# A graph network with four LSTM levels: two chunks out of phase, and a last layer computed from x and h

## The edit

The loop, its stage list and the segments go. Each engine gets a list of tokens of its own (`kind/chunk.what`, with PSUM banks behind a colon on TensorE), and waits are derived from the lists. Two chunks, an even and an odd one, have cells, gates and hidden states each; a unit of the recurrence now covers all 16 batches (levels 2 and 3 in two units of windows, level 4 in one of 512 columns instead of two of 256). The last layer starts from `u = xt + h` with d on the partitions, a transposed x being loaded from a new input; one product per batch with centred weights gives the centred row and three weighted ones (`w`), ScalarE takes the sum of squares and scales by the inverse deviation while it copies them out (`sq`, `ev`), and two fp32 matmuls per quad of batches apply the triangles, a third the bias (`a`). VectorE adds the diagonal part, takes the second sum of squares and scales (`rr`, `vv`, `ss`, `o`); GpSimd makes both inverse deviations, a quad at a time (`ra`, `rb`).

```diff
-TURN = [
-    ("L", 1, 0, 0, 0), ("T", 0, 8), ("eT", 0, 8), ("H", 1, 0, 0, 0), ("stats1", 0, 2),
...
-                    with eng.Fori(0, seg.turns) as n:
-                        for k, stage in enumerate(seg.stages):
-                            run(seg, n, k, stage)
...
+ORDER = {
...
+    "PE": """
...
+        x/5.410:2306 r/5.410 a/2.2:2 w/3.0:5 w/3.1:3 gz/6.1:01 w/3.2:4 x/5.420:7620 r/5.420 gh/6.1:67 w/3.3:2
+        a/2.3:1 w/3.4:0 w/3.5:6 w/3.6:7 w/3.7:5 x/5.430:3412 r/5.430 a/3.0:3 w/3.8:0 w/3.9:4 w/3.a:1 w/3.b:2
...
+GSLOTS = 2
+QUAD = 4
...
+def units(level):
+    return 4 if level == 1 else 1 if level == 4 else 2
...
+        gs = room[:, :].rearrange("t (q b k d) -> t q b k d", q=GSLOTS, b=QUAD, k=4)
...
+                elif kind == "w":
...
+                    nc.tensor.matmul(ps[:, bank, :], u_hi[:, :, b], hi, start=True, stop=False)
+                    nc.tensor.matmul(ps[:, bank, D:4 * D], u_hi[:, :, b], lo, start=False, stop=False)
+                    nc.tensor.matmul(ps[:, bank, :], u_lo[:, :, b], hi, start=False,
+                                     stop=True).then_inc(S["w_sums"], 1)
+                elif kind == "a":
...
+                    nc.tensor.matmul(o, part_r[:, :], bl_parts[:, :].unsqueeze(1).broadcast_to([128, QUAD, D]),
+                                     start=True, stop=False)
+                    nc.tensor.matmul(o, adj3[:, 1, :], gs[:, slot, :, 2, :], start=False, stop=False)
+                    nc.tensor.matmul(o, adj3[:, 2, :], gs[:, slot, :, 3, :], start=False,
+                                     stop=True).then_inc(S["a_sums"], 1)
...
+                elif kind == "sq":
...
+                    nc.scalar.activation(junk_act[:, b % (2 * QUAD), :], ps[:, BANKS["w", c, what][0], 0:D], ACT.Square,
+                                         scale=D ** -0.5, accum_out=ssq1[:, b:b + 1]).then_inc(S["ssq1_ready"], 1)
+                elif kind == "ev":
...
+                    need("rstd1_ready", ("ra", c, str(q)))
...
+                        need("a_sums", ("a", c0, str(q0)))
+                        need("r_ready", ("rr", c0, str(q0)))
+                    nc.scalar.activation(gs[:, slot, b % QUAD, :, :].rearrange("t k d -> t (k d)"),
+                                         ps[:, BANKS["w", c, what][0], :], ACT.Copy,
+                                         scale=rstd1[:, b:b + 1]).then_inc(S["g_ready"], 1)
...
+                elif kind == "u":
...
+                    nc.vector.tensor_tensor(out=xt[:, :, some], in0=xt[:, :, some], in1=h32[c % STREAMS][:, :, some],
+                                            op=ALU.add).then_inc(S["u_sum"], 1)
...
+                elif kind == "rr":
...
+                    nc.vector.scalar_tensor_tensor(out=v[:, some, :], in0=gs[:, slot, :, 1, :], scalar=adj_diag[:, 0:1],
+                                                   in1=gs[:, slot, :, 0, :], op0=ALU.mult,
+                                                   op1=ALU.add).then_inc(S["r_ready"], 1)
...
+                elif kind == "ss":
...
+                        last = nc.vector.tensor_tensor_reduce(out=junk_dve[:, b % (2 * QUAD), :], in0=v[:, b, :], in1=v[:, b, :],
+                                                              scale=1.0 / D, scalar=0.0, op0=ALU.mult, op1=ALU.add,
+                                                              accum_out=ssq2[:, b:b + 1])
...
+                elif kind == "o":
...
+                    nc.vector.tensor_tensor(out=v[:, some, :], in0=v[:, some, :],
+                                            in1=rstd2[:, some].unsqueeze(2).broadcast_to([T, QUAD, D]),
+                                            op=ALU.mult).then_inc(S["out_ready"], 1)
```

More of the change, by code:

```diff
@@ L103 @@
-EPILOGUE = [
[12 rows of a table removed]
[L116 to L171, removed]
-}
@@ L191 @@
[L191 to L205, removed]
-            self.through.append(dict(now))
-        self.per_turn = {n: now[n] - self.start[n] for n in NAMES}
-        self.banks, self.users = {}, [[] for _ in range(8)]
-        at = 0
-        for skip in range(8):
-            at = 0
-            for stage in stages:
-                if stage[0] == "pad":
-                    at += skip
-                elif stage[0] in BANKS:
-                    at += (aligned(stage) and at % 2) + banks_of(stage)
-            if at % 8 == 0 or ("pad",) not in stages:
-                break
-        at = 0
-        for k, stage in enumerate(stages):
-            if stage[0] == "pad":
-                at += skip
-            if stage[0] not in BANKS:
-                continue
-            n = banks_of(stage)
-            at += aligned(stage) and at % 2
-            self.banks[k] = [(at + j) % 8 for j in range(n)]
-            for j, bank in enumerate(self.banks[k]):
-                self.users[bank].append((k, j))
-            at += n
-    def end(self):
-        return {n: self.start[n] + self.turns * self.per_turn[n] for n in NAMES}
-    def read(self, k, j):
-        kind, *of = self.stages[k]
-        name, by = READ_BY[kind], k if kind == "L" else self.stages.index(("e" + kind, *of))
-        return name, self.through[by][name] - adds(self.stages[by])[name] + 1 + (j if kind == "L" else j // 2)
-    def last_reads(self, bank):
-        if not self.users[bank]:
-            return {}
-        name, at = self.read(*self.users[bank][-1])
-        return {name: self.start[name] + self.per_turn[name] - at}
-    def free(self, k, j):
-        bank = self.banks[k][j]
-        turn = self.users[bank].index((k, j))
-        if turn:
-            return [self.read(*self.users[bank][turn - 1])]
-        waits = {}
-        for seg in ([self.before] if self.before else []) + ([self] if self.turns > 1 else []):
-            for name, short in seg.last_reads(bank).items():
-                waits[name] = min(short, waits.get(name, short))
-        return [(name, self.start[name] - short) for name, short in sorted(waits.items())]
@@ new lines, in parse, with gates_of @@
+def parse(text):
+    tokens, banks = [], {}
+    for word in text.split():
+        name, _, at = word.partition(":")
+        kind, _, of = name.partition("/")
+        chunk, _, what = of.partition(".")
+        token = (kind, int(chunk) if chunk else None, what)
+        tokens.append(token)
+        banks[token] = [int(b) for b in at]
+    return tokens, banks
+TOKENS = {engine: parse(text)[0] for engine, text in ORDER.items()}
+BANKS = parse(ORDER["PE"])[1]
+def gates_of(what):
+    return (GG, GI, GO) if what[1] == "0" else (GG, GI, GF, GO)
@@ new lines, in signals @@
+def signals(kind, what):
+    if kind in ("x", "r"):
+        n = len(gates_of(what))
+        return {"gates": 0 if kind == "x" and n == 4 else n}
+    if kind == "c":
+        return {"c_ready": 1, "fc_ready": 0 if what[1] == "0" else 1}
+    if kind == "h":
+        return {"h_new": 1} if what == "430" else {"h_new": 1, "h_hi_done": 1, "h_done": 1}
+    if kind == "xg":
+        return {f"xg_loaded{what}": 16}
+    if kind == "st":
+        return {f"stored{int(what[0], 16) // QUAD}": 16}
+    if kind == "ld" and what in "234":
+        return {f"lstm_loaded{what}": 32}
+    return {
[13 rows of a table added]
+               "post": {"post_loaded": 32}}.get(what),
+    }[kind]
@@ new lines, in cumulate @@
+def cumulate():
+    count, totals = {}, {}
+    for tokens in TOKENS.values():
+        for token in tokens:
+            count[token] = {}
+            for name, n in signals(token[0], token[2]).items():
+                totals[name] = totals.get(name, 0) + n
+                count[token][name] = totals[name]
+    return count, totals
+COUNT, TOTALS = cumulate()
+def units(level):
+    return 4 if level == 1 else 1 if level == 4 else 2
+UNITS = [f"{p}{s}{u}" for p in range(1, LEVELS + 1) for s in range(p) for u in range(units(p))]
@@ new lines, in slot_of, with cell_of, earlier, before @@
+def slot_of(what):
+    return UNITS.index(what) % 2
+def cell_of(what):
+    return int(what[2]) % 2
+def earlier(chunk, what, same):
+    k = UNITS.index(what)
+    for j in range(k - 1, -1, -1):
+        if same(UNITS[j]) == same(what):
+            return chunk, UNITS[j]
+    for j in range(len(UNITS) - 1, -1, -1):
+        if same(UNITS[j]) == same(what):
+            return chunk - STREAMS, UNITS[j]
+def before(what):
+    p, _, u = (int(d) for d in what)
+    return {2: [f"10{u}", f"10{u + 2}"], 3: ["210", "211"][:u + 1], 4: ["320", "321"]}[p]
@@ new lines, in reader, with last_users @@
+def reader(token, j):
+    kind, chunk, what = token
+    if kind in ("x", "r"):
+        return ("act", chunk, what + GATE_NAMES[gates_of(what)[j]]), "acts"
+    by, name = {"gz": ("ez", "z_ready"), "gh": ("eh", "h1_ready"), "gy": ("ey", "y_ready"),
+                "gk": ("el", "h2_ready"), "w": ("ev", "g_ready"), "b0": ("bb", "bias_made"),
+                "b1": ("bc", "bias_made"), "wp": ("ws", "post_made")}.get(kind, ("vv", "v_ready"))
+    return (by, chunk, what), name
+def last_users():
```

(338 more changed lines are left out.)

843 lines of the change are left out of this document (367 added, 476 removed), and 52 rows, old and new, of tables (EPILOGUE, TURN, n).

## The computation

```python
def L0(x, adj, ...):
    h = relu(einsum('ts,bsh->bth', adj, x @ Wg0 + bg0))
    h = relu(einsum('ts,bsh->bth', adj, h @ Wg1 + bg1))
    for p in range(1, 5):                        # windows of p nodes
        nw = T // p
        wins = h[:, :nw * p, :].reshape(B * nw, p, H)
        last = lstm_last(Wih[p-1], Whh[p-1], bih[p-1], bhh[p-1], wins)
        h = h.at[:, arange(nw) * p + (p - 1), :].set(last)
    return h

def L1(x, W, adj, bias):
    h = einsum('bjf,kfo->kbjo', x, W)
    return diag(adj) @ h[0] + triu(adj, 1) @ h[1] + tril(adj, -1) @ h[2] + bias

x = layernorm(x + L0(x, adj, ...))
x = layernorm(x + L1(x, W, adj, bias))
```

## Where the time went without the edit

| | |
|---|---|
| median of 3 runs | 818.37 us (818.36 to 818.78) |
| profiled execution | 817.86 us, span 816.1 us |
| PE busy | 760.7 us (93%) |
| PEld (weight loads) busy | 592.2 us (73%) |
| DVE busy | 643.7 us (79%) |
| ACT busy | 558.9 us (68%) |
| POOL busy | 54.5 us (7%) |
| mean granted TensorE clock | 0.977 |

### Its profile

One profiled execution on the slowest core, in us unless ns is written; L12 is line 12 of the kernel. 1 busy time (PEld: TensorE's weight loads), 2 busy tenths in 40 slices (PEclk: granted clock), 3 DMA queues, 4 the chain that ended last, 5 costly groups with the idle time before them and its releaser, 6 DMA issues.

```text
span 816.1 us, 15758 instructions
## 1 busy us (share of the span) xinstructions
PE 760.7 (93%) x5280; PEld 592.2 (73%) x5280; DVE 643.7 (79%) x1507; ACT 558.9 (68%) x1153; POOL 54.5 (7%) x32
## 2 busy tenths in 40 slices
PE   8998999998999979999799997999999999699956
PEld 6655975797568965789657896478975798368856
DVE  3687798875988768887688776897798878877786
ACT  1865677657686576856768576775787659694744
POOL 0000001010010101001010010100101000100122
PEclk9999999999999999999999999999999999999969
DMA  7200020001200012000120001200020001100011
GB/s 223 103 1 1 2 104 1 1 2 53 104 0 0 0 52 103 0 0 0 52 103 0 0 0 53 103 0 0 0 104 1 1 2 53 53 0 2 1 52 52
DMA packets 7256, 28.23 MB, mean 35 GB/s; under 512 B 1057, under 2 KB 1953, under 8 KB 5281
## 3 DMA queue, kind: packets, MB, share of 16 engines
q1 hardware_dynamic: 7200, 27.61, 9.4%
HBM read 19.22 MB, written 8.39 MB: 34 GB/s over the span
## 4 chain that ended last, share of the span: by engine, by line
PE 57%; DVE 23%; ACT 10%; issue 8%; DMA 1%; POOL 1%; DVEq 0%; SPq 0%; POOLq 0%; ACTq 0%
PE ps L902 10%; PE ps L928 6%; PE ps L929 6%; PE ps L930 6%; ACT gate L549 5%; PE ps L940 4%; PE ps L942 4%; PE ps L941 4%; DVE h_new L780 4%; PE ps L867 3%; PE ps L858 3%; PE ps L890 3%; PE ps L892 3%; PE ps L891 3%; DVE cell L759 3%
## 5 line engine op out<-in xcount | busy, mean ns | idle before, releaser
L549 ACT ACTIVATE gate<-ps,gate_bias 128x256 f32<-128x256 f32 (+2 forms) x624 | 304.3, 562 | 61.5 <-PE ps L942 29.9
L557 ACT ACTIVATE tanh_c<-cell 128x256 f32<-128x256 f32 (+2 forms) x176 | 90.1, 512 | 127.3 <-DVE cell L759 66.6
L928 PE MATMUL ps<-h_hi,wih_hi 128*128 128x256 f16 (+2 forms) x528 | 163.7, 310 | 12.1 <-DVE h_lo L789 10.2
L929 PE MATMUL ps<-h_lo,wih_hi 128*128 128x256 f16 (+2 forms) x528 | 162.9, 309 | 0.0
L930 PE MATMUL ps<-h_hi,wih_lo 128*128 128x256 f16 (+2 forms) x528 | 162.8, 308 | 0.0
L780 DVE TENSOR_TENSOR h_new<-gate,tanh_c 128x256 f32<-128x256 f32 (+2 forms) x176 | 95.3, 542 | 62.3 <-ACT tanh_c L557 61.7
L940 PE MATMUL ps<-prev_hi,whh_hi 128*128 128x256 f16 (+2 forms) x384 | 115.9, 302 | 5.7 <-DVE prev_lo L789 5.7
L941 PE MATMUL ps<-prev_lo,whh_hi 128*128 128x256 f16 (+2 forms) x384 | 115.8, 301 | 0.0
L942 PE MATMUL ps<-prev_hi,whh_lo 128*128 128x256 f16 (+2 forms) x384 | 115.8, 301 | 0.0
L502 POOL TENSOR_TENSOR rstd<-var,minus_half 128x16 f32<-128x16 f32 (+1 forms) x22 | 53.0, 2409 | 755.8 <-DVE var L630 755.8
L902 PE MATMUL ps<-wl_sb,zk 128*128 128x128 f32 x768 | 89.5, 275 | 0.0
(11 more groups left out here) (83 smaller groups left out, 1260.3 us busy)
## 6 DMA issues: line engine op xcount, KB each, us to landing
xg<-x SPq DMA_DIRECT2D x16, 512.0 KB, 4.7
xr<-x SPq DMA_DIRECT2D x8, 1024.0 KB, 6.6
out<-v SPq DMA_DIRECT2D x7, 1024.0 KB, 4.8
wih_sb<-w_ih SPq DMA_DIRECT2D x4, 256.0 KB, 5.8
whh_sb<-w_hh SPq DMA_DIRECT2D x3, 256.0 KB, 7.1
out<-v SPq DMA_DIRECT2D x1, 512.0 KB, 2.6
out<-v SPq DMA_DIRECT2D x2, 256.0 KB, 2.0
wl_sb<-w_l SPq DMA_DIRECT2D x1, 192.0 KB, 5.7
```

What stands on the lines that cost most here:

```text
L549: nc.scalar.activation(gate[unit][g][:, 0:w], ps[:, seg.banks[k][j], 0:w], ACT.Tanh if g == GG else ACT.Sigmoid, bias=gate_bias[:, p - 1, ...
L557: nc.scalar.activation(tanh_c[unit][:, 0:w], cell[unit][:, 0:w], ACT.Tanh).then_inc(S["tanhc"], 1)
L928: nc.tensor.matmul(o, w_hi[:, g, :], x_hi, start=True, stop=False)
L929: nc.tensor.matmul(o, w_hi[:, g, :], x_lo, start=False, stop=False)
```

## Expected

The prediction took TensorE to bound the kernel in its steady turns. Off 818 us came 19 for columns, 18 for the loop, 7 for the clock and 5 for the end: 769 us, range 748 to 798 us.

## On the chip

Run time went down by 8.6%.

| | before | after |
|---|---|---|
| median of 4 runs | 818.37 us | 748.24 us (747.46 to 748.96) |
| ratio, 95% interval | | 0.9142 [0.9127, 0.9158] |
| profiled execution, span | 817.86, 816.1 us | 747.46, 745.7 us |
| PE busy, idle in the span | 760.7, 55.4 us | 728.7, 17.0 us |
| DVE, ACT, POOL busy | 643.7, 558.9, 54.5 us | 592.9, 507.0, 110.2 us |

The kernel is 70 us faster, 8.6%. Of the 70.4 us between the spans, 32.0 us are TensorE work and 38.4 us TensorE idle time.

The account below looks back on a forecast made before the run.

Parts of the forecast that it names:

- The loop: At the loop's four returns: VectorE's 18.5 us pauses vanish unrolled, 18 us; granted clock rises from 0.98 to 1.00, 7 us.
- The last layer's columns: TensorE's matmuls and transposes in the last layer: 1.33 us a batch falls to 1.18, 19 us over 128 batches.
- VectorE and ScalarE don't become the bound: Both lose normalisation passes and small level-4 instructions, so neither was expected to become the bound; no time given.
- No gap but the loop's return, and 5 us for the end: TensorE bounds steady turns, busy 91.68 of 92 us in one; the end, 41 us with 25 busy, gains 5 us.
- The strongest rival: GpSimd's 2.4 us step stalls TensorE once in each of 32 quads: 77 us back, 846 us; chance of slower 0.09.

## Review

### Why the prediction was right, and where it was short

The forecast was 769 us, 49 us less than before, in a range of 748 to 798 us; 748.24 us came, 70 us less. That the range still holds it is luck: it lies 0.24 us inside, and two of the four runs lie below 748 us. The direction and the bound held: TensorE was busy 93% of the span before and 98% after. The sum was too small by 21 us, mainly because it gave only 5 us, for the end alone, to the waits of the first turn, the last turn and the end, where 17 us were to be had.

**The loop, put at 18 us of waits and 7 us of clock: held.** The kernel before with its loop merely written out took 794.8 us, 24.3 us less than 819.1 us. TensorE's idle time fell by 18.1 us. The forecast had taken VectorE's 18.5 us of pauses for this; TensorE's own waits at the four returns were 16.5 us, and the rest fell elsewhere. TensorE's busy time fell by 6.7 us with the same matmuls. After each return's pause it had run at a granted clock of 0.50, the lower level, 1.2 GHz: 12.3 us of matmuls in all, which full speed, if it halves them, an estimate, shortens by 6.1 us.

**The last layer's columns, put at 19 us: nearly held.** A batch now costs TensorE 1.21 us, where the forecast had 1.18. By start-to-start times of the trace before, the old layer cost 0.54 us for the products with the adjacencies, 0.67 us for those with the weights and 0.13 us for the transposes, 1.34 us; so the saving is 0.13 x 128 = 17 us. That most of such time counts was shown by adding 27 us of matmuls to the new layer: the kernel slowed by 23.1 us.

**"VectorE and ScalarE don't become the bound": held.** They are busy 80% and 68% of the span.

**No gap but the loop's return, and 5 us for the end: this is the step that failed.** I read a window with 91.68 of 92 us busy as the steady state. For the middle turns that is right: with the loop written out, TensorE idles 0.9 us in 90 us of them. But the first turn has no last layer to fill its waits, the last turn has no convolutions, and behind it the last layer stands alone. Windows of the kernel before with its loop written out (us; busy of PE; clock; DMA share; GB/s), then of the kernel after:

```profile
0.00:84.00 84.00, 75.34 (x436) 0.98 0.24 80
84.00:674.00 590.00, 584.64 (x4184) 1.00 0.08 31
674.00:791.30 117.30, 94.05 (x663) 0.92 0.07 28
```

```profile
0.00:84.00 84.00, 82.58 (x470) 1.00 0.28 86
84.00:631.00 547.00, 545.10 (x2911) 1.00 0.08 27
631.00:745.70 114.70, 100.98 (x393) 0.97 0.15 55
```

Written out, the kernel before still leaves TensorE idle for 37.3 us of 791.3 us: 8.7 us up to 84 us, 5.4 us in the middle and 23.3 us from 674 us on. The largest group of waits (14.0 us) is for the split of the hidden state on VectorE. The kernel after idles 17.0 us of 745.7 us: 1.4, 1.9 and 13.7 us. So 17 of the 20.3 us between them lie in the first and the last stretch. They are what two chunks out of phase and an order per engine brought together.

That the phase has a part in it was shown with orders laid out by one rule: two chunks at once took 765.6 us and one chunk at a time 784.5 us, with the same operations and the same units. One wide unit at level 4 in place of two narrow ones, which changed nothing with two chunks (764.3 us), cost 31 us more with one (815.9 us). The order counts beside the phase. From the written-out kernel before, 794.8 us, the new last layer with such a rule-laid order of one chunk at a time takes off 10.4 us, the second chunk 18.8 us, the wide unit 1.3 us, and the change's own orders, with the same operations, another 16.0 us to 748.2 us. TensorE is busy 62.6 of the first 64 us in the change's orders and 55.9 to 56.6 us in the rule-laid ones. With other orders the steps would differ, as one chunk at a time in orders as good as the change's was not run; so how the 20.3 us divide between phase and order stays open.

**The strongest rival, a GpSimd step of 2.4 us before TensorE in each of 32 quads, 77 us: did not come.** Its price was misread, too: 2.4 us is the mean over two sizes, 3.19 us for 128x16 elements and 1.04 us for 128x4, and a quad's step is of the small size. ScalarE did wait 35.0 us for the deviations, but TensorE had other matmuls to run meanwhile, and at most 6.6 us reached it.

So the ledger of the 70.4 us between the two profiled spans is: 18.1 us of waits and 6.7 us of TensorE time by writing the loop out, most of both at its returns; 20.3 us of waits, most of them in the first and the last stretch, filled by the second chunk and the orders; 25.3 us of TensorE work. Of these 25.3 us, 17 us are the last layer's columns, and about 4 us are the clock. Windows at a granted clock of 0.50 in which TensorE works, of the kernel before with its loop written out, then of the kernel after:

```profile
80.10:83.50 3.40, 3.02 (x15) 0.50 0.00 0
677.40:680.80 3.40, 3.40 (x9) 0.50 0.02 5
755.90:766.10 10.20, 4.75 (x25) 0.50 0.23 92
```

```profile
711.80:715.20 3.40, 3.40 (x10) 0.50 0.00 0
```

That is 11.2 us of work at the lower level against 3.4 us; if full speed halves the 7.8 us between them, an estimate, it is worth 3.9 us. The 4 to 5 us that remain were not taken apart. The wide unit at level 4 is one candidate: between two rule-laid orders with two chunks, it took 4.7 us off TensorE's busy time (738.9 to 734.1 us).

### What to carry to other kernels

When an engine is the bound, add up all its idle time in the trace, the first and the last turn too, and not only the largest gap in the steady state: here the waits at the loop's return were 16.5 us, and 37 us were left without the loop, 32 of them in the first 84 and the last 117 us. A recurrence's hand-overs between engines are filled by independent work in the same queue: other layers did it in the middle turns, and a second chunk where those are missing. In these orders widening a unit was free with a second chain beside it (1.3 us) and dear without one (31 us). Write a loop out before judging anything else if an engine pauses for microseconds at its top with no releaser.

### What the runs showed of the hardware

A loop's return cost 4.6 to 4.7 us on VectorE, four times, and TensorE, which stood 4.1 to 4.2 us for it, then ran 512 columns every 0.42 us instead of 0.23, at a granted clock of 0.50. A GpSimd power of 128x16 elements took a mean of 3.19 us in the kernel before, and one of 128x4 still 1.04 us there and 1.15 to 1.39 us in the kernel after, so four small ones cost more than a large one:

```profile
L502 POOL TENSOR_TENSOR rstd<-var,minus_half 128x16 f32<-128x16 f32 x14 | 44.7, 3191 | 717.9 <-DVE var L630 717.9
L502 POOL TENSOR_TENSOR rstd<-var,minus_half 128x4 f32<-128x4 f32 x8 | 8.3, 1040 | 37.9 <-DVE var L630 37.9
```

Weight loads from the two fp32 tiles with a stride of 64 bytes (`u_hi`, `u_lo`) took medians of 300 to 319 ns in the kernel after, against 188 to 192 ns from contiguous fp32 tiles there. The sum of squares on ScalarE is two records, 288 ns and an accumulator read of 215 ns:

```profile
L624 ACT ACTIVATE junk_act<-ps 128x128 f32<-128x128 f32 x128 | 34.9, 288 | 18.8 <-PE ps L970 18.1
L624 ACT ACTIVATION_READ_ACCUMULATOR junk_act<-ps 128x1 f32 x128 | 27.5, 215 | 0.0
```
